# Which engine makes the low parts of expert 0's weights

### Which function is being tuned?

```python
def xattn(h, adj_raw, Wq, Wk, gamma_raw):          # h = ctx_512, adj_raw = layernorm(x)
    ...                                            # sim = Q K^T, per batch 256 x 256
    threshold = jax.lax.top_k(sim, 76)[0][:, :, -1:]
    A = jax.nn.sigmoid(sim) * (sim >= threshold)
    A = (A + jnp.swapaxes(A, -1, -2)) * 0.5
    gamma = jax.nn.sigmoid(gamma_raw)
    return (1.0 - gamma) * adj_raw + gamma * A

def ffn(x, router_w, gate_w, up_w, down_w):        # E, F, H, K = 8, 688, 256, 2
    ...                                            # combine: softmax of the two best logits
    g = jnp.einsum('th,efh->etf', xf, gate_w)
    u = jnp.einsum('th,efh->etf', xf, up_w)
    y = jnp.einsum('etf,ehf->eth', silu(g) * u, down_w)
    return jnp.einsum('te,eth->th', combine, y)

x = x + xattn(ctx_512, layernorm(x), ...)          # LN1
x = x + ffn(layernorm(x), ...)                     # LN2
```

### Which lines change?

POOL makes all six low pieces of expert 0, three right after LN1's scale and bias, and three after VectorE has written `missed_any`, just before the masks. Each waits for its high piece. VectorE keeps the low parts of the experts 1 to 7.

```diff
@@ vector engine
-            for i in range(len(GU_PIECES)):
-                w_low(0, i)
             x_lo(0)
-            for i in range(len(GU_PIECES), NP):
-                w_low(0, i)
             for e in range(E):
                 hidden(e, 0)
                 hidden(e, 1)
@@ POOL, behind ln_bias
+            def first_w_low(i):
+
+                pool.wait_ge(w_hi_ready, i + 1)
+                last = split_low(nc.gpsimd, 0, i)
+                if i == NP - 1:
+                    last = split_low_rest(nc.gpsimd, 0)
+                last.then_inc(w_lo_ready, 1)
+
+            for i in range(3):
+                first_w_low(i)
+            pool.wait_ge(missed_seen, 1)
+            for i in range(3, NP):
+                first_w_low(i)
             for b in range(B):
                 j = slice(b * TPB, (b + 1) * TPB)
                 pool.wait_ge(stats2_ready, TPB * (b + 1))
```

### What does the profiler show before the change?

One profiled execution on the slowest core, in us unless ns is written; L12 is line 12 of the kernel. 1 busy time (PEld: TensorE's weight loads), 2 busy tenths in 40 slices (PEclk: granted clock), 3 DMA queues, 4 the chain that ended last, 5 costly groups with the idle time before them and its releaser, 6 DMA issues.

```text
span 200.3 us, 3369 instructions
## 1 busy us (share of the span) xinstructions
PE 158.4 (79%) x1155; PEld 153.1 (76%) x1155; DVE 145.6 (73%) x394; ACT 106.8 (53%) x227; POOL 93.4 (47%) x134
## 2 busy tenths in 40 slices
PE   6930002999724899999999999999999999999900
PEld 5830002999714789999999999999999999999900
DVE  4557499988988688949949949949859859856300
ACT  2055998306550058567577577477487487454000
POOL 4078814006341771004844844835835835506470
PEclk9995555699955899999999999999999999999995
DMA  3899100003332239476478378389388312202240
GB/s 87 286 374 353 49 3 0 0 5 105 108 122 96 61 95 304 164 235 206 52 224 280 52 222 286 41 245 276 44 265 252 37 61 26 29 0 29 27 55 0
DMA packets 18499, 25.82 MB, mean 129 GB/s; under 512 B 6832, under 2 KB 12464, under 8 KB 18480
## 3 DMA queue, kind: packets, MB, share of 16 engines
q1 hardware_dynamic: 14464, 20.38, 29.7%
q0 software_dynamic: 3856, 5.06, 15.4%
q10 hardware_dynamic: 160, 0.15, 0.3%
HBM read 21.35 MB, written 4.49 MB: 129 GB/s over the span
## 4 chain that ended last, share of the span: by engine, by line
PE 68%; DVE 13%; POOL 6%; issue 5%; DMA 3%; ACT 1%; POOLq 0%; ACTq 0%; DVEq 0%
PE ps L548 16%; PE ps L507 11%; PE ps L513 11%; PE ps L508 11%; PE ps L374 4%; PE ps L497 3%; PE ps L558 2%; PE ps L570 2%; POOL out L1259 2%; PE ps L378 1%; DMA ctx_sb<-in_ctxT 1%; PE ps L419 1%; DVE stats L802 1%; DMA xg<-xn_rows,gather_ids 1%; PE ps L422 1%
## 5 line engine op out<-in xcount | busy, mean ns | idle before, releaser
L1259 POOL DMA_INDIRECT out<-y,scatter_ids x24 | 40.2, 1673 | 55.5 <-DVE y L1065 50.9
L507 PE MATMUL ps<-xt_hi,w_hi 128*128 128x288 f32 (+1 forms) x176 | 50.3, 301 | 0.2 <-DVE att L1035 0.2
L508 PE MATMUL ps<-xt_hi,w_lo 128*128 128x288 f32 (+1 forms) x176 | 49.3, 295 | 0.0
L291 DVE TENSOR_TENSOR w_lo<-raw,w_hi 128x688 fp32r<-128x688 f32 (+2 forms) x48 | 39.9, 850 | 0.2
L513 PE MATMUL ps<-xt_lo,w_hi 128*128 128x288 f32 (+1 forms) x176 | 38.0, 297 | 0.0
L1249 POOL DMA_INDIRECT xg<-xn_rows,gather_ids x24 | 27.7, 1154 | 14.2 <-DVE gather_ids L1013 7.2
L374 PE MATMUL ps<-ones_f 128*128 128x128 f32 x84 | 15.6, 356 | 22.7 <-DVEq L974 21.6
L507 PEld LDWEIGHTS ps<-xt_hi,w_hi 128*128 128x128 f32 (+1 forms) x176 | 32.7, 186 | 0.5 <-DVE att L1035 0.4
L508 PEld LDWEIGHTS ps<-xt_hi,w_lo 128*128 128x128 f32 (+1 forms) x176 | 32.8, 187 | 0.0
L717 ACT CAST w_hi<-raw 128x688 fp32r<-128x688 f32 (+1 forms) x42 | 32.5, 790 | 0.2
L374 PEld LDWEIGHTS ps<-ones_f 128*128 128x128 f32 x84 | 14.4, 264 | 22.8 <-DVEq L974 21.7
(11 more groups left out here) (157 smaller groups left out, 261.2 us busy)
## 6 DMA issues: line engine op xcount, KB each, us to landing
raw<-in_down SPq DMA_DIRECT2D x8, 640.0 KB
raw<-in_gate SPq DMA_DIRECT2D x8, 624.0 KB
raw<-in_up SPq DMA_DIRECT2D x8, 624.0 KB
xn_rows<-xn SPq DMA_DIRECT2D x2, 528.0 KB, 3.0
xs<-in_x SPq DMA_DIRECT2D x1, 1024.0 KB, 6.9
raw<-in_down_rest SPq DMA_DIRECT2D x16, 48.0 KB
raw<-in_gate SPq DMA_DIRECT2D x8, 64.0 KB
raw<-in_up SPq DMA_DIRECT2D x8, 64.0 KB
```

The source lines that it names most:

```text
L291: return ns.tensor_tensor(w_lo[slot][:, c0:c1], raw[slot][:, c0:c1], w_hi[slot][:, c0:c1].bitcast(F32), ALU.subtract)
L507: nc.tensor.matmul(out, w_hi[s][:, c:c + width], xt_hi[:, k, :], start=(k == 0), stop=False)
L508: nc.tensor.matmul(out, w_lo[s][:, c:c + width], xt_hi[:, k, :], start=False, stop=False)
L1259: pool.indirect_dma_start(out=out_rows, in_=y[e % 2][t][:], in_offset=None, out_offset=bass.IndirectOffsetOnAxis(ap=scatter_ids[0:rows, c: ...
```

### What were the times without the change?

| what | value |
|---|---|
| median of the runs | 202.66 us |
| the profiled execution, its time | 201.98 us |
| its span | 200.3 us |
| granted TensorE clock, mean of the span | 0.904 |
| TensorE matmuls, busy | 158.4 us, 79% |
| VectorE, busy | 145.6 us, 73% |
| ScalarE, busy | 106.8 us, 53% |
| POOL, busy | 93.4 us, 47% |
| low parts of all experts (line 291, VectorE) | 48 instructions, 39.9 us, mean 850 ns |

### Did it help?

Slower: a run takes 3.5% more time than it did.

The kernel after takes 210.47 us, the median of 4 runs (208.7 to 211.12), beside 202.87 us for the kernel before (median of 4, 202.53 to 204.02). The ratio is 1.035 with a 95% interval of 1.027 to 1.043 (an estimate over the runs; the two medians alone give 1.037): slower by 7.6 us. The profiled execution took 211.01 us, its span is 209.3 us (before: 200.3 us).

The account below looks back on a forecast made before the run. The prediction took TensorE to bound the kernel from about 71 us on, and VectorE's path from 33 to 43 us; 1.4 plus about half of 4.5, less 0.3, made plus 3.4 us: 206.0 us, range 202.3 to 210.0.

Parts of the forecast that it names:

- The direction: Whole kernel: slower by over 1% at chance 0.65, within 1% at 0.31, faster by over 1% at 0.04.
- The other way that it named: At the masks: VectorE keeps the port, POOL waits, only the 0.3 us counts: 202.4 us; no chance of its own.
- The size of a piece: POOL's low pieces: 688 elements take an estimated 1.5 us, scaled from 0.29 us for 128.
- The search: Last threshold search, two VectorE instructions at 34.51 us: held up by POOL's second piece, losing 1.4 us.
- The masks: Eight VectorE masks of 3.48 us beside POOL's later pieces: lose up to 4.5 us taking turns; about half counted.
- The gain: Before the first hidden block: VectorE freed of the last two low pieces wins 0.3 us, knock-on included.

### Why was the prediction right in direction and too small?

**The cause.** The kernel lost 7.6 us (202.87 to 210.47 us, ratio 1.035) because POOL's weight pieces, subtractions of two SBUF tiles of 1.3 to 1.8 us each when alone, held up VectorE instructions that read two SBUF tiles and lie on the path that sets the end: two of the threshold search (0.76 to 3.63 us) and the eight masks (3.48 to 7.65 us). With one operand of these VectorE instructions read from PSUM and POOL's work left where it was, they took 0.74 and 3.45 us, and the kernel took 200.92 us. The same operands with the pieces on VectorE gave 202.37 us. The kernel before took 203.38 us beside these two. So the instructions held up, 7.0 us together, are shown to be the cause; TensorE's lower clock behind them, 1.4 us more, is read from the traces.

**The direction was right.** The prediction read from one row of the kernel before, a small POOL instruction that ended together with a VectorE instruction of two SBUF inputs, that such a pair excludes each other, and concluded that a long POOL piece would hold VectorE up. The Trainium skill, "SBUF — State Buffer", section "Who interferes with whom", says the same of a VectorE instruction with two SBUF inputs and a POOL instruction that reads SBUF; the run with the PSUM operand agrees. VectorE's maxima (0.74 us for two) and its counting instructions (0.48 us), with one SBUF input, kept their length while a piece ran from 32.96 us. The other way that it named, that VectorE's queued masks go on and POOL waits, did not come: POOL's work got 0.9 us longer, VectorE's 7.0 us.

**The size of a piece was nearly right.** The forecast took 1.5 us for 688 columns from a POOL row of 128 columns, whose 0.29 us scale to 1.56 us; it was 1.65 us undisturbed and 1.73 us on average in the kernel after. An estimate from the Trainium skill, "GPSIMD Engine Reference", section 3.1, where 2048 columns of a two-input addition take 4497 ns, is also 1.5 us.

**The search was mis-sized.** The prediction counted 1.4 us: the two instructions wait once, for the rest of the piece under way. They lost 2.87 us, each being held up by a piece of its own: POOL's next piece began before the second of them got its turn.

**The masks were the step that failed most.** The prediction counted 2.2 us for them. It wrote "up to 4.5 us" if the engines take turns and then counted half. They took turns strictly: the loss was 4.17 us, nearly the bound. For the half it gave no row. The same 7.65 us stood in the run in which POOL made only the last three pieces (208.68 us), and 3.48 us in the run with only the first three (206.48 us; 203.38 us for the kernel before, beside both).

**TensorE's clock had no term in the sum.** While VectorE was late, TensorE idled 2.48 and 2.44 us, and then ran at the lower level, 1.2 GHz (granted clock 0.50 from 49.5 to 51.5 us): the same two symmetrising products took 1.06 instead of 0.60 us. That is 0.76 us at the residual and 0.67 us more until the token lists, 1.4 us together. In the run with only the first three pieces on POOL it was 1.23 us, through filling products that took 4.11 instead of 2.52 us and stood in front of real ones.

**The gain was near the forecast in the trace.** The prediction gave 0.3 us for freeing VectorE of the last two pieces; the stretch from expert 0's to expert 1's token split shrank by 0.43 us (11.80 to 11.37 us). It was 11.40 us with only the last three pieces on POOL, and stayed at 11.79 us with only the first three, where VectorE kept the last two. By medians the change without the conflict gained more, 1.45 us (202.37 to 200.92 us, both with the PSUM operand). The first four pieces had been free already, in VectorE's wait of 2.57 us.

The sum of the measured terms: 2.87 + 4.17 + 1.43 + 0.80 in the gather stretch - 0.43, and 0.15 of drift, is 9.0 us, the difference of the two profiled spans. The medians of the runs differ by 7.6 us. The forecast of 206.0 us had 3.4 us where the medians have 7.6, and the measured median lies 0.5 us above its range.

**What stays open.** The 0.80 us of the gather stretch comes from the third, small gather of expert 0: TensorE waits 1.12 us for it in the kernel after and 0.28 us before. The same wait was 0.98 us with only the last three pieces on POOL, 0.45 us with the PSUM operand and all pieces on VectorE, and there was none with only the first three or with all of them and the PSUM operand. With one profile of each kernel it can't be said whether this is the change's work or chance. The 0.8 us by which the change without the conflict gains more in its medians than in its profile (1.45 against 0.6 us) isn't placed either.

### What carries over to other kernels?

Before moving elementwise work to POOL, list what VectorE does in the same time and count the instructions that read two SBUF tiles: if both engines have several in a row, count for each of VectorE's a delay of up to one whole POOL instruction, as long as POOL has pieces left: here 7.0 us, where the five pieces and the rest that did the delaying take some 8.7 us undisturbed. Look too at whether one of VectorE's operands still stands in PSUM: reading it there cost nothing here, and with it the move that had lost 7.6 us gained 1.5 us by the medians, 0.6 us of it found in the traces. And when a chain in front of TensorE gets longer, add what its clock loses in the wait.

### What was not expected of the hardware?

- Neither engine was starved: with a piece pending, POOL got its turn between two VectorE instructions issued one behind the other, and VectorE between two pieces. VectorE, with instructions of 0.42 to 0.48 us against pieces of 1.3 us and more, lost by far the most: 7.0 us in all, against 0.9 us for POOL (5.05 + 5.17 + 0.90 us, against 4.87 + 4.66 + 0.72 us undisturbed).
- VectorE's scalar_tensor_tensor over 256 fp32 columns takes the same with one operand in PSUM as with both in SBUF: 0.75 and 0.76 us for two, 3.45 and 3.48 us for eight.
- In two kernels TensorE idled 2.5 us in front of 20 filling products; it began them at a granted clock of 1.00, the clock then fell to 0.50, and they took 4.11 us. Without that idle time, in the kernel before, they took 2.52 us.
